# Attention scores in 32x32 tiles: relative passes over the near keys only, far keys from a key table with the last relative row added

### What is the reference?

```python
# B=4, L=512, H=16 heads, dk=8, MAX_LEN=128, relative_k has 255 rows
rel_pos = jnp.arange(L)[None, :] - jnp.arange(L)[:, None] + (MAX_LEN - 1)
rel_k = relative_k[rel_pos]
scores = jnp.einsum('bhld,bhrd->bhlr', Q, K) * scale
scores = scores + jnp.einsum('bhld,lrd->bhlr', Q, rel_k)
attn = jax.nn.softmax(scores, axis=-1)
```

### What does the change do?

The key table `KC` is `KF` with the last relative row added. `near_keys` gives the number of keys that the relative passes still cover for a group of 8 queries: the first query's position plus 136, at most 512. It is 136 for the first group of a batch, 8 more for each following one, and 512 for the last 17 of the 64 groups. Beyond it one content matmul against `KC` gives the finished score. The content matmul against `KF` covers the near keys. The number of content matmuls of a group with far keys is thus two instead of one.

```diff
+        relk_last = sb("relk_last", [P, 1])
+        KC = sb("KC", [P, 2, SEQ])
...
+            pool.dma_start(relk_last[:, :], bass.AP(tensor=relk_in.tensor, offset=NREL - 1, ap=[[0, P // HD], [NREL, HD], [1, 1]]),
+                           allow_slow_non_contiguous=True)\
                 .then_inc(S["bias_in"], 16)
...
+            def near_keys(l0):
+
+                return min(SEQ, l0 + GQ + MAX_LEN)
...
                     for g in range(NROW):
-                        pe.matmul(ps[QUAD * g:QUAD * (g + 1), bank_of(n, r), :],
+                        near = near_keys(STEP * i + GQ * g)
+                        if near < SEQ:
+                            pe.matmul(ps[QUAD * g:QUAD * (g + 1), bank_of(n, r), near:SEQ],
+                                      QKD[rows, b % 2, STEP // GQ * i + g, :, :].rearrange("p h q -> p (h q)"),
+                                      KC[rows, b % 2, near:SEQ], start=True, stop=False, skip_group_check=True)
+                for r in range(NROW):
+                    rows = slice(QUAD * r, QUAD * (r + 1))
+                    for g in range(NROW):
+                        near = near_keys(STEP * i + GQ * g)
+                        pe.matmul(ps[QUAD * g:QUAD * (g + 1), bank_of(n, r), 0:near],
                                   QKD[rows, b % 2, STEP // GQ * i + g, :, :].rearrange("p h q -> p (h q)"),
-                                  KF[rows, b % 2, :], start=True, stop=False)
+                                  KF[rows, b % 2, 0:near], start=(near == SEQ), stop=False, skip_group_check=True)
...
                             l0 = STEP * i + GQ * g
+                            near = near_keys(l0)
                             x0 = SEQ - RQ - l0 - RQ * half
-                            m = pe.matmul(ps[QUAD * g:QUAD * (g + 1), bank_of(n, r), :],
+                            m = pe.matmul(ps[QUAD * g:QUAD * (g + 1), bank_of(n, r), 0:near],
                                           QR[rows, b % 2, half, STEP // GQ * i + g, :, :].rearrange("p h q -> p (h q)"),
-                                          RK[rows, x0:x0 + SEQ], start=False, stop=(half == 1))
+                                          RK[rows, x0:x0 + near], start=False, stop=(half == 1), skip_group_check=True)
...
-                    dve.tensor_scalar(KF[:, par, :], got, bias_k[:, 0:1], float(SCALE), ALU.add, ALU.mult).then_inc(S["proj_out"], 1)
+                    dve.tensor_scalar(KF[:, par, :], got, bias_k[:, 0:1], float(SCALE), ALU.add, ALU.mult).then_inc(S["kf"], 1)
+                    dve.wait_ge(S["kf"], b + 1)
+                    dve.tensor_scalar(KC[:, par, :], KF[:, par, :], relk_last[:, 0:1], None, ALU.add).then_inc(S["proj_out"], 1)
```

More of the change, by code:

```diff
@@ L182, in hybrid_block @@
           lg_mm lg top g_e top_2 rows g_mm cols gated map_mm map y_mm moe
-          bias_mm bias_out proj proj_out vp tables ov_zero scores max prob inv norm tr pt_act pt_dve or_ orm ov acc ovs y2 xo wo_zero wo_in stored""".split()
+          bias_mm bias_out proj kf proj_out vp tables ov_zero scores max prob inv norm tr pt_act pt_dve or_ orm ov acc ovs y2 xo wo_zero wo_in stored""".split()
         S = {n: sem("s_" + n) for n in names}
@@ L248, in _ @@
             pool.dma_start(relv_last[:, :], bass.AP(tensor=relv_in.tensor, offset=(NREL - 1) * HD, ap=[[0, P], [1, HD]]))\
+                .then_inc(S["bias_in"], 16)
+            pool.dma_start(relk_last[:, :], bass.AP(tensor=relk_in.tensor, offset=NREL - 1, ap=[[0, P // HD], [NREL, HD], [1, 1]]),
+                           allow_slow_non_contiguous=True)\
                 .then_inc(S["bias_in"], 16)
@@ L852, in attention_constants @@
                 dve.wait_ge(S["tables"], TABLES)
-                dve.wait_ge(S["bias_in"], 16 * (2 + 2))
+                dve.wait_ge(S["bias_in"], 16 * (2 + 3))
             layer_norm(1, 1, attention_constants)
```

### What did one profiled run look like?

The page is one execution under the profiler, slowest core; times in us unless marked ns, Lnnn a source line. Parts: engine busy times, 40 slices in busy tenths (PEclk is TensorE's granted clock), DMA queues, the critical chain, the costliest instruction groups (busy, mean ns, idle before and its releaser), DMA issues.

```text
span 774.6 us, 33761 instructions
## 1 busy us (share of the span) xinstructions
PE 675.8 (87%) x15508; PEld 422.1 (54%) x15508; DVE 488.8 (63%) x1062; ACT 352.6 (46%) x818; POOL 329.9 (43%) x324
## 2 busy tenths in 40 slices
PE   4625789386899999999999999999999999999756
PEld 1212234243466667666666766666666666666624
DVE  1998743745677666657766665776665566655444
ACT  3735542340545445444544554554554454554330
POOL 3870800300555544454554454454454445454220
PEclk9958979686999999999999999999999999999966
DMA  5050000000000000000000000000000000000001
GB/s 154 0 165 0 5 0 0 0 1 1 2 4 4 4 3 4 5 3 3 4 4 3 5 3 4 4 3 4 3 4 3 4 4 3 4 4 4 4 0 54
DMA packets 2332, 9.42 MB, mean 12 GB/s; under 512 B 538, under 2 KB 600, under 8 KB 1936
## 3 DMA queue, kind: packets, MB, share of 16 engines
q1 hardware_dynamic: 1776, 7.10, 2.7%
q0 software_dynamic: 416, 0.17, 0.5%
HBM read 6.19 MB, written 1.11 MB: 9 GB/s over the span
## 4 chain that ended last, share of the span: by engine, by line
PE 82%; DVE 11%; ACT 3%; issue 3%; DMA 1%; SPq 0%; POOL 0%; DVEq 0%
PE ps L450 19%; PE ps L466 15%; PE ps L441 9%; PE ps L505 8%; PE ps L490 7%; PE ps L521 4%; PE ps L334 2%; PE ps L415 2%; PE ps L514 2%; PE ps L337 2%; PE ps L366 2%; PE ps L396 2%; DVE XN L708 2%; PE ps L397 1%; PE ps L401 1%
## 5 line engine op out<-in xcount | busy, mean ns | idle before, releaser
L317 POOL TENSOR_TENSOR PROB<-PROB,inv_sum 128x512 f32<-128x512 f32 x256 | 263.2, 1041 | 314.6 <-DVE inv_sum L899 314.6
L666 ACT ACTIVATE PROB<-ps,neg_max 128x512 f32<-128x512 f32 x256 | 174.6, 684 | 98.9 <-DVE neg_max L895 98.8
L895 DVE TENSOR_REDUCE neg_max<-ps 128x1 f32<-128x512 f32 x256 | 173.3, 680 | 54.5 <-PE ps L450 54.4
L450 PE MATMUL ps<-RK,QR 32*32 32x512 f32 x4096 | 169.5, 600 | 0.0
L673 ACT ACTIVATE PT<-ps 128x512 f32<-128x512 f32 x128 | 76.1, 594 | 188.4 <-PE ps L466 188.3
L905 DVE COPY PT<-ps 128x512 f32<-128x512 f32 x128 | 88.5, 692 | 114.4 <-PE ps L466 112.8
L466 PE MATMUL ps<-ident,PROB 128*128 128x128 f32 x1024 | 138.2, 277 | 5.9 <-ACT PT L673 3.8
L466 PEld LDWEIGHTS ps<-ident,PROB 128*128 128x128 f32 x1024 | 112.6, 143 | 50.6 <-issue 27.1
L450 PEld LDWEIGHTS ps<-RK,QR 32*32 32x32 f32 x4096 | 78.5, 103 | 72.3 <-issue 54.1
L441 PE MATMUL ps<-KF,QKD 32*32 32x512 f32 x2048 | 78.8, 606 | 7.9 <-DVE VC L878 5.3
L505 PE MATMUL ps<-PT,VP 128*8 128x64 f32 x3328 | 63.9, 219 | 2.0 <-issue 2.0
(11 more groups left out here) (161 smaller groups left out, 623.4 us busy)
## 6 DMA issues: line engine op xcount, KB each, us to landing
RV<-relv_all SPq DMA_DIRECT2D x1, 2560.0 KB, 13.6
WL<-weights_in SPq DMA_DIRECT2D x1, 1060.0 KB, 10.6
X<-x_in SPq DMA_DIRECT2D x4, 256.0 KB, 3.9
out<-X SPq DMA_DIRECT2D x4, 256.0 KB, 2.2
W<-weights_in SPq DMA_DIRECT2D x1, 708.5 KB, 14.1
RK<-relk_all SPq DMA_DIRECT2D x4, 128.0 KB
bv_row<-bv_in POOLq DMA_DIRECT2D x1, 64.0 KB, 9.7
WO_quad<-wo_in POOLq DMA_DIRECT2D x4, 16.0 KB, 2.0
```

Of the source, the lines that this page charges most:

```text
L317: pool.tensor_tensor(prob, prob, inv_sum[:, n % 2, r:r + 1].to_broadcast([P, SEQ]), ALU.mult).then_inc(S["norm"], 1)
L450: m = pe.matmul(ps[QUAD * g:QUAD * (g + 1), bank_of(n, r), :], QR[rows, b % 2, half, STEP // GQ * i + g, :, :].rearrange("p h q -> p (h q) ...
L666: act.activation(PROB[:, n % 2, r, :], ps[:, bank_of(n, r), :], ACT.Exp, bias=neg_max[:, n % 2, r:r + 1], accum_out=row_sum[:, n % 2, r:r ...
L895: dve.tensor_reduce(neg_max[:, n % 2, r:r + 1], ps[:, bank_of(n, r), :], AX_X, ALU.max, negate=True).then_inc(S["max"], 1)
```

### How long did it take before?

| what | before |
|---|---|
| time, median of 3 | 772.9 us |
| the profiled execution: its time, its span | 776.64 us, 774.6 us |
| PE (matmul) busy | 675.8 us, 87% of the span |
| DVE, ACT, POOL busy | 488.8, 352.6, 329.9 us |
| chain that ended last, share of PE | 82% (line 450: 19%, line 441: 9%) |
| busy from 320 to 456 us: PE, DVE, ACT, POOL | 135.22, 91.69, 67.42, 66.70 of 136 us |
| granted TensorE clock, 320 to 728 us | 1.00 |
| mean of one record, 512 columns, 32x32 (lines 450, 441) | 600, 606 ns |
| mean of one record, 64 and 256 columns (lines 505, 514) | 219, 379 ns |

### What happened to the run time?

Run time went up by 1.5%.

| | before | changed |
|---|---|---|
| time, median | 773.45 us (771.26 to 775.73, 4 executions) | 785.93 us (783.74 to 788.79, 4 executions) |
| ratio to before | | 1.0149, 95% interval 1.0116 to 1.0182 |
| the profiled execution: time, span | 776.64, 774.6 us | 787.46, 785.4 us |
| PE records (matmul, and as many weight loads) | 15,508 | 17,012 |
| fetches of 16 KB of instructions (q8) | 122 | 134 |

What follows compares the result with a forecast made beforehand. TensorE was taken to bound the attention. Step savings summed to about 4.5 us a batch, 18 us over four batches, less 5 us for waits and the softmax chain, giving 760 us, range 748 to 772.

Steps and rivals of the forecast that it cites:

- TensorE is the limit in the attention: Through the attention, TensorE was taken as the limit, busy 135.22 of 136 us, with DVE next at 91.69.
- Fewer columns save time at about 0.83 ns each: Score records: 64 and 256 columns take 219 and 379 ns, so 0.83 ns a column.
- A record costs the longer of its columns, over 16 tiles, and a floor of 17 ns: Score records: 512 columns over 16 tiles would be 27 ns; 17 ns was an estimated floor for short records.
- The forecast for the sixth step of a batch: Scores with about 308 near keys: 0.55 + 2.2 us, saving 0.55 us.
- The ninth: Scores of a batch's ninth step: nothing gained.
- The tenth to twelfth: Scores of these steps: extra records cost more than the few dropped columns, 0.1 to 0.4 us lost each.
- The first was forecast at 2.5 us: First step's scores: 32 far records at about 26 ns and 96 at the floor, saving 0.85 us.
- In every second step the last bank waits for DVE's copy and ScalarE's exponential: Score blocks: bank 3's content starts 1.3 us late; faster work ahead lengthens the wait; 5 us taken off.
- The four DVE additions and the small transfer: Four extra DVE additions and one small transfer lie off the path; nothing was taken off for them.
- The strongest way to the other side: Scores: 16 ns issue plus columns in sequence; extra records 0.38 us outweigh columns 0.33, 776 us; slower by over 0.3%: 0.10.

### Why was the prediction wrong?

The main cause of the measured outcome: the far keys became a pass of their own in 32 more short matmul records a step, and those cost more than the shorter relative passes brought. With the relative passes over the near keys and no far pass the kernel took 750.6 us, 26.6 less than the kernel before beside it (777.2). With the far pass it takes 785.9, 12.5 more than the kernel before beside it (773.5). So the far pass costs 35 us by the plain difference and 39 by the distances from before. It costs so much mainly as it is made of many instructions: with the whole content in 32x128 matmuls, which do four tiles' work in one instruction, the same change took 745.2 us. How this slows TensorE is seen in the trace: 20 stops of over 0.6 us inside the score passes, 19.9 us in all, where no wait of the program is open. Each ends 2.25 to 2.88 us after a fetch of 16 KB of instructions began, and all lie a multiple of 256 TensorE instructions apart (give or take one), which is what such a fetch holds. From the same point on the kernel before had none that long, and one is left in the 32x128 form.

Point by point:

- **TensorE is the limit in the attention.** Right. Its score blocks grew by 11.2 us and the span by 10.8; the time between the blocks grew by 0.9.
- **Fewer columns save time at about 0.83 ns each.** Right, and seen alone: without the far pass the kernel is 26.6 us faster, where 141 columns less in each of four passes of a tile would give 30. In the fifth step of a batch the undisturbed block of the change takes 2.84 us in place of 3.33.
- **A record costs the longer of its columns, over 16 tiles, and a floor of 17 ns, and so the 32 far records cost about 0.5 us a step.** This is the step that failed. It has no term for a tile's own fixed time, and none for the arrival of instructions. The period of a tile is 0.556 us for 512 columns (3.33 us over six records). At 0.83 ns a column 0.43 us of that are columns and 0.13 are fixed, and in 32x32 tiles nothing hides them: the far pass adds 0.25 us to an undisturbed block (2.84 us in place of 2.59). And the dense short records use up the fetched instructions before the next ones come. The forecast for the sixth step of a batch was 2.75 us; its block averages 3.70 (3.33 before). The ninth was to be level and averages 4.03. The tenth to twelfth were to lose 0.1 to 0.4 us and lose 0.7 to 0.9 us (4.41, 4.40 and 4.20 after 3.73, 3.67 and 3.33). The first was forecast at 2.5 us; the two that no stop disturbs have 2.67 and 2.64, 21 ns a record where the floor was put at 17, and a third has 3.33. The figures of the steps don't follow from the rule as it was stated either: by it a far record of the first step (364 columns on average) would be 19 ns and not 26, and the sixth step 2.2 us.
- **In every second step the last bank waits for DVE's copy and ScalarE's exponential, and so 5 us of the gain are lost.** This was a misreading of the trace of before. The bank that starts 1.3 us after the first waits for an exponential that had ended 1.4 us ahead of the block. The weight loads of that block (L441 content, L450 relative) show what happened:

```profile
403.07 0.21 PEld L441 LDWEIGHTS ps<-KF,QKD 32*32 32x32 f32 x25
403.90 0.12 PEld L441 LDWEIGHTS ps<-KF,QKD 32*32 32x32 f32 x4 [0.62 <-issue]
403.92 0.10 PEld L450 LDWEIGHTS ps<-RK,QR 32*32 32x32 f32 x1
403.93 0.12 PEld L441 LDWEIGHTS ps<-KF,QKD 32*32 32x32 f32 x3
```

  The first three banks have 24 loads. The 25th, of the last bank, had gone through before the pause, so its wait was over. The pause ends 2.58 us after a fetch began, at the place that all stops share: it is one of the stops that the change multiplied, already there before. It isn't in every second step either: only 3 of the 64 steps (the eleventh of three batches) look like this. The softmax chain wasn't what mattered in the change: with the content only split and no relative pass shorter, the kernel took 809.9 us, 32.8 more than before, and with the change in 32x128 form, the chain being as long, it took 745.2.
- **The four DVE additions and the small transfer cost nothing.** DVE's busy time grew by 2.3 us in all, and the time between the score blocks by 0.9; nothing in the outcome needs them.
- **The strongest way to the other side: 16 ns of issue for every record, one after the other with its columns, 776 us.** The side was the right one and the reason half of it: the records' number decides, but not by a fixed time each. In a block that nothing disturbs, 72 records take 3.35 us and 96 take 3.33. The price is paid in stops of up to 1.7 us and in the tile's fixed time, and is larger. The sum was also off: 64 relative records a step with 141 columns less on average, over 16 tiles, are 0.47 us and not 0.33, more than the 0.38 us set against them, so by its own terms this rival would not have been slower. That it named the side is luck.

Of the 35 us that the far pass costs, 18 are gaps of over 0.6 us behind a fetch (19.9 less 1.6 without the pass) and about 12 the fixed time (0.25 us in about 47 steps' worth of groups); the other 5 (9 by the distances from before) are not told apart, and shorter stops at the same places are among them. What stays open is the inner working: no run changed the fetches and nothing else. That a stop waits for a fetch rests on its distance behind one, on its place at every 256th instruction, and on no wait being open. When TensorE asks for the next instructions, and why some fetches are in time, wasn't tried.

### What carries over to other kernels?

Where TensorE is packed with 32x32 tiles, count instructions beside columns. Cutting columns while adding short records can lose: here each tile paid about 0.13 us for a further 32x32 record (with 160 to 312 far keys, undisturbed blocks of the kernel that was only split took 3.58 us in place of 3.33), and a dense burst of short ones outran the instruction fetch. Where the four column groups read the same moving data, write them as one 32x128 matmul; here that was worth 12.5 us by itself, took the price of a further pass down to about 0.02 us in the first eight steps of a batch, and turned the change from a loss of 12.5 us into a gain of 19.4. Look for idle time marked "issue" in the middle of a run of matmuls, and compare its end with the instruction queue's transfers and its place with a count of the instructions. Before a late start is put down to a wait, look up when the instruction that it would wait for ended.

### What did the runs show that I had not expected?

- Instruction fetches can hold TensorE in a kernel that is bound by matmuls. The waits of the changed kernel's weight loads have them:

```profile
PEld ps L469 <- issue: 31.1, 84, 1.7
```

  The columns are us in total, times and the longest. Before, the same loads had 54.1 us in 190 waits, none longer than 0.7 us. The total fell and the longest grew. The total of such a row says little here, the longest tells.
- The number of matmul records within an undisturbed score block made no difference at 512 columns: 72 or 96 records, 3.35 or 3.33 us.
- Records start out of the program's order where their tiles differ. In the block of before shown above, the last three content records were loaded at 403.93 us and started at 404.35, behind 13 relative records that come after them in the program.
- The far pass costs about the same beside long relative passes (32.8 us) and beside short ones (35 to 39 us), and both times far more than its 12 us of fixed time.
